# A graph layer on one core: high and low halves of edge rows and third-layer weights side by side, four banks of sums and four for the rest

## The chip, the cores and the metric

The program runs on one core of a Trainium2 chip. The metric is device time in microseconds, the median of several executions. TensorE multiplies, VectorE and ScalarE work elementwise, GpSimd issues indirect DMAs (gathers), SyncE issues plain ones. PSUM, where TensorE's results land, has eight banks of 128 x 512 fp32.

## What is computed

12,500 nodes of 256 features, 200,000 edges sorted by target. The layer normalises the nodes, adds to each node a relational graph convolution and a linear attention, normalises again, and adds a mixture of six experts of which each node uses its best two:

```python
xn = _layernorm(x)
x = x + gnn(xn, edges, types, weights) + mix(xn)          # 8 relations; 8 heads
f = _layernorm(x)
h1 = relu(einsum('bsd,edh->bseh', f, expert_w1) + expert_b1)
h2 = relu(einsum('bseh,ehf->bsef', h1, expert_w2) + expert_b2)
expert_out = einsum('bsef,efo->bseo', h2, expert_w3) + expert_b3
x = x + (the two best experts of expert_out, weighted)
```

All is fp32. Where the kernel uses the faster fp32r type it keeps accuracy by splitting a number into a high part (rounded to fp32r) and a low part (the rest), and adds three products: high by high, high by low, low by high.

## The kernel before

A first stage (to about 757 us) writes for each node and relation a row of `y_tab` (node features times the relation's weight) and the normalised nodes to DRAM. A second stage (757 to 909 us) sums the attention's keys over all nodes, four tiles of 128 nodes in each of nine steps, and begins with the edges of the first nodes. Then comes the main loop, which the change is about: 25 blocks ("supers") of four tiles of 128 nodes, the last of two. Iteration i runs the experts of block i and, between them, the edges, root product and attention of block i+1.

**Edges.** The edges of a tile lie in 17 tiles of 128 edges, taken in portions of 6, 6 and 5, so twelve portions (`PARTS`), 68 edge tiles, to a block. GpSimd gathers the 128 rows of an edge tile from `y_tab` into `ring` (`SLOTS` portions; `portion`, L1171). Portions 0 to 3 (`PLAIN`) are used as they come: VectorE makes a table `sel` that has an edge's weight where the edge's target is (`weighted`, L1387), and TensorE multiplies `sel` by the rows in plain fp32 (`aggregate`, L1725). For portions 4 to 11 ScalarE writes the high part of the weighted rows (`high`, `row_hi`, L1228), VectorE a 0/1 table `hot_r` (`one_hot`, L1396) and the low part (`low_rows`, `row_lo`, L1404), and TensorE multiplies the table by both, two products of 256 columns (L1731). `portion_used` counts portions that TensorE has consumed; it frees ring slots and tables. `AHEAD_W3` says ahead of which expert's third layer TensorE takes which portions, `SPLIT_AT` at which expert the halves of which portions are made.

**Sums.** `acc`, two banks, holds the four tiles' sums of 256 columns: root product (`root`), all portions, and attention (`close_sum`). VectorE adds them to x and takes statistics (`sums_and_statistics`), ScalarE the square root, VectorE the reciprocal (L1489) with which an iteration opens, and the scaling (`scales`).

**Items.** All other products go through six banks in turn. They are numbered in the order in which TensorE makes them, 48 to an iteration: queries, transposes, router, and for each expert first layer (`h1`), second layer (`h2`) and third layer (`w3`). Item k takes bank k modulo 6, and `give` makes TensorE wait until the engine that reads the item before it in that bank has emptied it:

```python
plan[kind, arg] = (i % NBANK, count0 + i + 1, eng, count[eng])
```

A hidden layer is two items of 512 columns, six products each. ScalarE reads one twice (high part L1241, ReLU in place L1242), VectorE takes the low part (`h_lo`, L1507) and so empties it. A third layer is two items of two tiles, 2 x 6 products of 256 columns; VectorE multiplies each tile by its gate and adds it to `y` (L1549), 256 columns an instruction. Before the first and after each expert's `h_lo`, VectorE does the tables and low rows of the coming portions; `drain` between two of its instructions makes the second see what the first wrote.

## Time and profile before

| | |
|---|---|
| median of 3 runs | 3102.13 us (3101.2 to 3102.83) |
| profiled execution | 3104.01 us, span 3102.5 us |
| busy, share of the span | PE 96%, DVE 71%, ACT 58%, POOL 56% |
| granted TensorE clock, mean | 0.981 |
| chain that ended last, by engine | POOL 32%, PE 30%, issue 10%, DVE 2% |

The page names engines PE (TensorE), DVE (VectorE), ACT (ScalarE), POOL (GpSimd). Shares of busy time are means over stages with different limits; GpSimd's 56% are made up of a first stage with almost nothing and a loop with a gather nearly all the time. The time between a gather's end and the next one's start counts as idle, "issue". Matmuls overlap in the records, so a product's price is read from start to start.

### The profile page before, as it was taken

Reading aid. Unit: us, or ns where it says so; the run is one execution under the profiler, and the core shown is the slowest. Engines: PE = TensorE matmul, PEld = TensorE weight load, DVE = VectorE, ACT = ScalarE, POOL = GpSimd, SP = SyncE. Lnnn points to the kernel's source line nnn. Section 1 sums busy time; section 2 is a strip of 40 time slices with the busy share of each in tenths; the row PEclk is TensorE's granted clock in tenths of the full one; section 3 lists DMA queues with packets and bytes.
Section 4 is the critical chain, followed back from the end, with each engine's and each line's share of the span. In section 5 each row is a group of like instructions: output and inputs, shape, how many; then the busy total and the mean of one; then the engine's idle time right before and its main releaser. Section 6 shows DMA issues by size and latency. Waiting matters only on the chain.

```text
span 3102.5 us, 47383 instructions
## 1 busy us (share of the span) xinstructions
PE 2989.9 (96%) x16807; PEld 2605.6 (84%) x16808; DVE 2187.5 (71%) x5304; ACT 1797.4 (58%) x3421; POOL 1734.2 (56%) x1696
## 2 busy tenths in 40 slices
PE   5999999997889999999999999999999999999998
PEld 4888888776678888888888888888888888888887
DVE  3479756422568877777788777778777777877775
ACT  3555555553356666566666666566656666666555
POOL 1000000001767777777777777777777777777750
PEclk8999999998989999999999999999999999999999
DMA  6676555555634344444433444443444444344430
GB/s 232 249 266 232 211 197 220 215 194 220 226 115 128 105 127 127 131 127 123 125 113 118 126 133 127 121 128 112 120 127 131 128 123 125 112 119 128 131 86 10
DMA packets 179834, 456.67 MB, mean 147 GB/s; under 512 B 46604, under 2 KB 104918, under 8 KB 159405
## 3 DMA queue, kind: packets, MB, share of 16 engines
q0 software_dynamic: 80352, 219.14, 24.4%
q1 hardware_dynamic: 97074, 232.64, 20.6%
q8 instruction: 134, 2.20, 0.3%
q10 hardware_dynamic: 2172, 1.85, 0.2%
q14 instruction: 102, 0.84, 0.1%
HBM read 296.01 MB, written 158.29 MB: 146 GB/s over the span
## 4 chain that ended last, share of the span: by engine, by line
POOL 32%; PE 30%; issue 10%; DVE 2%; ACT 1%; SPq 1%; DMA 0%; DVEq 0%; ACTq 0%; POOLq 0%
POOL ring L1171 32%; PE bank L1668 18%; PE acc L1725 4%; PE acc L1731 3%; PE acc L1740 1%; PE acc L1668 1%; DVE row_lo L1404 1%; PE bank L1815 1%; ACT row_hi L1228 1%; PE bank L1695 0%; DMA xk<-xt_tab 0%; DVE zv L1576 0%; PE bank L1830 0%; PE bank L1714 0%; PE bank L1781 0%
## 5 line engine op out<-in xcount | busy, mean ns | idle before, releaser
L1171 POOL DMA_INDIRECT ring<-y_tab,tab x1666 | 1719.7, 1032 | 534.4 <-issue 504.4
L1241 ACT ACTIVATE h_hi<-bank,bias_t 128x512 fp32r<-128x512 f32 (+1 forms) x600 | 408.1, 680 | 340.0 <-PE bank L1668 308.9
L1507 DVE TENSOR_TENSOR h_lo<-bank,h_hi 128x512 fp32r<-128x512 f32 (+1 forms) x600 | 387.6, 674 | 268.4 <-ACT bank L1242 266.0
L792 PE MATMUL yb<-wr_hi,xhl 128*128 128x512 f32 x1568 | 511.7, 399 | 31.3 <-ACT yst L353 25.2
L1228 ACT ACTIVATE row_hi<-ring,tab 128x256 fp32r<-128x256 f32 x1091 | 451.2, 498 | 74.3 <-issue 62.8
L1404 DVE SCALAR_TENSOR_TENSOR row_lo<-ring,tab,row_hi 128x256 fp32r<-128x256 f32 x1091 | 447.8, 477 | 45.7 <-ACT row_hi L1228 45.7
L353 ACT ACTIVATE yst<-yb 128x512 f32<-128x512 f32 x392 | 231.1, 596 | 321.9 <-PE yb L792 285.3
L1242 ACT ACTIVATE bank<-bank,bias_t 128x512 f32<-128x512 f32 (+1 forms) x600 | 387.2, 645 | 0.0
L792 PEld LDWEIGHTS yb<-wr_hi,xhl 128*128 128x128 f32 x1568 | 296.8, 189 | 104.6 <-ACT yst L353 26.1
L1668 PE MATMUL bank<-ew_hi,h_hi 128*128 128x256 f32 x1176 | 345.1, 293 | 1.9 <-DVE h_lo L1507 1.8
L1668 PE MATMUL bank<-ew_lo,h_hi 128*128 128x256 f32 x1176 | 330.3, 281 | 0.0
L1668 PE MATMUL bank<-ew_hi,h_lo 128*128 128x256 f32 x1176 | 329.6, 280 | 0.0
L792 PE MATMUL yb<-wr_lo,xhl 128*128 128x512 f32 x784 | 312.0, 398 | 0.0
L1163 POOL IOTA base_t<- 128x98 f32 x1 | 0.2, 224 | 551.5 <-POOLq L107 551.5
L1731 PE MATMUL acc<-row_hi,hot_r 128*128 128x256 f32 x1091 | 276.2, 290 | 30.5 <-DVE row_lo L1404 30.5
L1731 PE MATMUL acc<-row_lo,hot_r 128*128 128x256 f32 x1091 | 272.4, 286 | 0.0
L1725 PE MATMUL acc<-ring,sel 128*128 128x256 f32 x1150 | 264.4, 379 | 0.0
L1668 PE MATMUL bank<-h_hi,ew_hi 128*128 128x512 f32 (+1 forms) x600 | 243.6, 406 | 1.7 <-DVE h_lo L1507 1.7
L1731 PEld LDWEIGHTS acc<-row_hi,hot_r 128*128 128x128 f32 x1091 | 212.3, 195 | 37.2 <-DVE row_lo L1404 33.4
L1668 PE MATMUL bank<-h_hi,ew_lo 128*128 128x512 f32 (+1 forms) x600 | 238.6, 398 | 0.0
L1668 PE MATMUL bank<-h_lo,ew_hi 128*128 128x512 f32 (+1 forms) x600 | 238.6, 398 | 0.0
L1725 PEld LDWEIGHTS acc<-ring,sel 128*128 128x128 f32 x1150 | 214.1, 190 | 28.6
(274 smaller groups left out, 5849.5 us busy)
## 6 DMA issues: line engine op xcount, KB each, us to landing
y_tab<-yst SPq DMA_DIRECT2D x97, 1024.0 KB, 3.9
ring<-y_tab,tab POOLq DMA_INDIRECT x1666, 2.8
xt_tab<-xhl SPq DMA_DIRECT2D x25, 1024.0 KB, 3.9
xc<-xt_tab SPq DMA_DIRECT2D x25, 1024.0 KB, 5.4
x<-x_tab SPq DMA_DIRECT2D x49, 256.0 KB, 3.3
xs<-in_x SPq DMA_DIRECT2D x24, 512.0 KB, 6.0
x_tab<-xs SPq DMA_DIRECT2D x24, 512.0 KB, 5.0
out<-y SPq DMA_DIRECT2D x24, 512.0 KB
```

The lines of the kernel that those rows point to most:

```text
L353: act.activation(yst[:, h, 2 * b:2 * b + 2, :], yb[(YB * u + b) % 3][:, :].rearrange("p (r n) -> p r n", r=2), ACT.Copy).then_inc(y_ev, 1)
L792: last = pe.matmul(out_ap, a, b, start=(i == 0), stop=(i == len(parts) - 1))
L1171: pool.indirect_dma_start(out=out_ap, out_offset=None, in_=y_tab[:, :], in_offset=bass.IndirectOffsetOnAxis(ap=idx_ap, axis=0)).then_inc(s ...
L1228: last = act.activation(row_hi[:, p % BUFS, q, :], ring[:, p % SLOTS, q, :], ACT.Copy, scale=tab[:, n % 2, t, k, 2:3])
L1241: act.activation(dest[:, m, 0:W], b[:, 0:W], ACT.Relu, bias=bias)
L1242: act.activation(b[:, 0:W], b[:, 0:W], ACT.Relu, bias=bias).then_inc(h_set, 1)
L1404: last = dve.scalar_tensor_tensor(out=row_lo[:, p % SLOTS, q, :], in0=ring[:, p % SLOTS, q, :], scalar=tab[:, n % 2, t, k, 2:3], in1=row_h ...
L1507: gone(dve.tensor_tensor(lo_[:, m, 0:W], bank[plan[kind, (e, m)][0]][:, 0:W], hi[:, m, 0:W].bitcast(F32), ALU.subtract))
L1668: last = pe.matmul(out_ap, a, b, start=(begin and i == 0), stop=(not more and i == len(parts) - 1), skip_group_check=more)
L1725: last = pe.matmul(sums(t), sel[:, p % BUFS, q, :], ring[:, p % SLOTS, q, :], start=False, stop=False, skip_group_check=True)
L1731: last = pe.matmul(sums(t), hot_r[:, p % BUFS, q, :], half, start=False, stop=False, skip_group_check=True)
L1740: last = pe.matmul(sums(t), qf[:, k, t * NT:(t + 1) * NT], kw_sb[:, k, :], start=False, stop=(k == KC - 1), skip_group_check=True)
```

## The change

The two halves of a weighted edge row, of a third-layer weight and of a root weight stand next to each other in memory (`halves`, `w3`, `wqr`), and one product of 512 columns gives both halves' results side by side in a bank of its own. High by high and high by low are then one product, and low by high a second one of 256 columns. The two halves of a sum are added by VectorE. All portions are treated alike, so `sel` and `weighted` go. PSUM is divided anew: `acc` has four banks, one to a tile, and items have four banks; a third layer has four items, one to a tile, and an iteration 60 items. The ring has four slots, each free when the low rows are made (`lo_ready`). The gates and third-layer bias go through one fp32r product, with three copies of the gates in 96 rows.

```diff
-SLOTS, BUFS = 6, 2
+SLOTS, BUFS = 4, 2
-PLAIN = 4
-AHEAD_W3 = {0: (3,), 1: (4,), 2: (5, 6), 3: (7, 8), 4: (9, 10), 5: (11,)}
-SPLIT_AT = {0: (4,), 1: (5, 6), 2: (7, 8), 3: (9, 10), 4: (11,)}
+AHEAD_W3 = {0: (2,), 1: (3, 4), 2: (5, 6), 3: (7, 8), 4: (9, 10), 5: (11,)}
+SPLIT_AT = {0: (3, 4), 1: (5, 6), 2: (7, 8), 3: (9, 10), 4: (11, PARTS), 5: (PARTS + 1,)}
...
-            acc = psum(pc, "acc", (P, SUB * C))
-            NBANK = 6
+            acc = psum(pc, "acc", (P, SUB * 2 * C))
+            acc_parts = acc[:, :].rearrange("p (t h c) -> p t h c", t=SUB, h=2)
+            NBANK = 4
...
-                    items += [("w3", (e, i), "dve") for i in range(halves)]
+                    items += [("w3", (e, i), "dve") for i in range(nodes)]
...
+            def halves_free(eng, n, p):
+                if nth_portion(n, p) >= BUFS:
                     eng.wait_ge(portion_used, portions_before(n, p - BUFS) + 1)
...
-                    pool.wait_ge(portion_used, portions_before(n, p) - SLOTS + 1)
+                    if nth_portion(n, p) >= SLOTS:
+                        pool.wait_ge(lo_ready, nth_portion(n, p) - SLOTS + 1)
...
-                        dve.tensor_tensor(x1[:, 2 * h:2 * h + 2, :], acc[:, 2 * h * C:2 * (h + 1) * C].rearrange("p (t c) -> p t c", t=2),
-                                          x1[:, 2 * h:2 * h + 2, :], ALU.add).then_inc(x1_done, 1)
+                        two = slice(2 * h, 2 * h + 2)
+                        dve.tensor_tensor(x1[:, two, :], acc_parts[:, two, 0, :], x1[:, two, :], ALU.add)
+                        dve.drain()
+                        dve.tensor_tensor(x1[:, two, :], acc_parts[:, two, 1, :], x1[:, two, :], ALU.add).then_inc(x1_done, 1)
...
                         for h in range(T // 2):
-                            b = take(i, plan, "w3", (e, h))
-                            for t in (2 * h, 2 * h + 1):
-                                last = dve.scalar_tensor_tensor(out=y[:, t, :], in0=b[:, (t % 2) * C:(t % 2 + 1) * C],
...
+                            for part in range(2):
+                                for t in (2 * h, 2 * h + 1):
+                                    b = take(i, plan, "w3", (e, t)) if part == 0 else bank[plan["w3", (e, t)][0]]
+                                    last = dve.scalar_tensor_tensor(out=y[:, t, :], in0=b[:, part * C:(part + 1) * C],
+                                                                    scalar=gate[:, t, e:e + 1],
+                                                                    in1=(y if e or part else x1)[:, t, :],
+                                                                    op0=ALU.mult, op1=ALU.add)
+                                    if part:
+                                        gone(last)
+                                dve.drain()
+                            if h == 0 and len(coming) == 2:
                                 low_rows(i + 1, coming[0])
+                                one_hot(i + 1, coming[1])
...
+                    pe.wait_ge(lo_ready, nth_portion(n, p) + 1)
+                    for q, (t, k) in enumerate(tiles_of_portion(p)):
+                        last = pe.matmul(sums(t), hot_r[:, p % BUFS, q, :], halves[:, p % BUFS, q, :, :], start=False, stop=False,
+                                         skip_group_check=True)
...
+                        for t in range(T):
+                            b = give(i, plan, "w3", (e, t))
+                            nodes = slice(t * NT, (t + 1) * NT)
+                            for k in range(KC):
+                                pe.matmul(b[:, :], h2_hi[:, k, nodes], w3[:, e, k, :, :], start=(k == 0), stop=False,
+                                          skip_group_check=True)
+                                last = pe.matmul(b[:, 0:C], h2_lo[:, k, nodes], w3[:, e, k, 0, :], start=False,
+                                                 stop=(k == KC - 1), skip_group_check=True)
```

VectorE, an expert in the middle of an iteration (e = 2, after `h_lo` and the attention's `qf`); before:

```order
L1396 TENSOR_TENSOR hot_r<-iota_w,rel_w 128x768 [waits portion_used]
L1396 TENSOR_TENSOR hot_r<-iota_w,rel_w 128x640 [waits portion_used]
L1549 SCALAR_TENSOR_TENSOR y<-bank,gate,y 128x256 [waits items_full]
L1549 SCALAR_TENSOR_TENSOR y<-bank,gate,y 128x256
L1404 SCALAR_TENSOR_TENSOR row_lo<-ring,tab,row_hi 128x256 [waits hi_ready]
L1404 SCALAR_TENSOR_TENSOR row_lo<-ring,tab,row_hi 128x256 x5
L1549 SCALAR_TENSOR_TENSOR y<-bank,gate,y 128x256 [waits items_full]
L1549 SCALAR_TENSOR_TENSOR y<-bank,gate,y 128x256
L1404 SCALAR_TENSOR_TENSOR row_lo<-ring,tab,row_hi 128x256 [waits hi_ready]
L1404 SCALAR_TENSOR_TENSOR row_lo<-ring,tab,row_hi 128x256 x4
```

and now:

```order
L1397 TENSOR_TENSOR hot_r<-iota_w,rel_w 128x768 [waits portion_used]
L1554 SCALAR_TENSOR_TENSOR y<-bank,gate,y 128x256 [waits items_full] x2
L1554 SCALAR_TENSOR_TENSOR y<-bank,gate,y 128x256 x2
L1406 SCALAR_TENSOR_TENSOR halves<-ring,tab,halves 128x256 [waits hi_ready]
L1406 SCALAR_TENSOR_TENSOR halves<-ring,tab,halves 128x256 x5
L1397 TENSOR_TENSOR hot_r<-iota_w,rel_w 128x640 [waits portion_used]
L1554 SCALAR_TENSOR_TENSOR y<-bank,gate,y 128x256 [waits items_full] x2
L1554 SCALAR_TENSOR_TENSOR y<-bank,gate,y 128x256 x2
L1406 SCALAR_TENSOR_TENSOR halves<-ring,tab,halves 128x256 [waits hi_ready]
L1406 SCALAR_TENSOR_TENSOR halves<-ring,tab,halves 128x256 x4
```

Each pair of multiply-adds has become two pairs, with a drain behind each (drains are not shown), and the second table stands behind the first portion's low rows.

TensorE, the end of an iteration: the last expert's third layer (`ew2` by `h2`) and the queries of the next iteration (`xc`, `wqr`), with the numbers of the banks; before, from the third layer's second item on:

```order
L1668 MATMUL bank5<-ew2_hi,h2_hi 128x256 [waits dve_emptied]
L1668 MATMUL bank5<-ew2_lo,h2_hi 128x256
L1668 MATMUL bank5<-ew2_hi,h2_lo 128x256
...
L1668 MATMUL bank0<-xc,wqr_hi 128x512 [waits dve_emptied,xc_in]
L1668 MATMUL bank0<-xc,wqr_hi 128x512
...
L1668 MATMUL bank1<-xc,wqr_hi 128x512 [waits dve_emptied]
```

and now:

```order
L1808 MATMUL bank0<-ew2,h2_hi 128x512 [waits dve_emptied]
L1810 MATMUL bank0<-ew2,h2_lo 128x256
...
L1808 MATMUL bank1<-ew2,h2_hi 128x512 [waits dve_emptied]
L1810 MATMUL bank1<-ew2,h2_lo 128x256
...
L1808 MATMUL bank3<-ew2,h2_hi 128x512 [waits dve_emptied]
L1810 MATMUL bank3<-ew2,h2_lo 128x256
...
L1676 MATMUL bank0<-xc,wqr 128x512 [waits dve_emptied,xc_in]
L1676 MATMUL bank0<-xc,wqr 128x512 x5
L1676 MATMUL bank1<-xc,wqr 128x512 [waits dve_emptied]
```

The third layer was in banks 4 and 5 and is now in all four, 0 to 3; the queries follow in banks 0 and 1 as before.

## Rows read from the trace of the kernel before

**Rows 1.** Stretches of the loop: length, busy time (instructions) of each engine, clock

```profile
core 0: us, PE busy (x) PEld busy (x) DVE busy (x) ACT busy (x) POOL busy (x), PEclk, DMA share, GB/s
909.10:1529.00 619.90, 619.90 (x3736) 553.29 (x3735) 495.31 (x1275) 393.36 (x744) 478.31 (x465) 1.00 0.42 123
1529.00:2980.70 1451.70, 1435.89 (x8546) 1278.54 (x8546) 1131.64 (x2913) 891.46 (x1697) 1120.11 (x1089) 0.99 0.42 124
```

**Rows 2.** The reciprocal that opens an iteration: durations in ns, first and last start

```profile
L1489 DVE RECIPROCAL rstd_c<-std_c x25: 166/178/179, 909.0 to 3059.1; 128x4 f32<-128x4 f32 x24, 128x2 f32<-128x2 f32 x1
```

**Rows 3.** Waits of GpSimd, 909 to 2981: us in total, times, longest

```profile
POOL ring L1171 <- PE acc L1731: 1.4, 4, 0.5
```

**Rows 4.** Waits of VectorE, 909.1 to 2980.7: us in total, times, longest

```profile
DVE h_lo L1507 <- ACT bank L1242: 230.9, 220, 4.9
DVE sel L1387 <- PE acc L1725: 55.0, 23, 2.6
DVE row_lo L1404 <- ACT row_hi L1228: 42.5, 38, 4.2
DVE qf L1372 <- PE bank L1704: 25.6, 23, 1.1
DVE lg L1423 <- PE bank L1781: 22.6, 23, 1.0
DVE y L1549 <- PE bank L1668: 14.7, 27, 1.1
```

**Rows 5.** VectorE's groups, 909.1 to 2980.7: busy us, mean ns, idle before

```profile
L1404 DVE SCALAR_TENSOR_TENSOR row_lo<-ring,tab,row_hi 128x256 fp32r<-128x256 f32 x1035 | 424.8, 477 | 42.5 <-ACT row_hi L1228 42.5
L1507 DVE TENSOR_TENSOR h_lo<-bank,h_hi 128x512 fp32r<-128x512 f32 x552 | 361.2, 684 | 233.0 <-ACT bank L1242 230.9 <-issue 0.4
L1396 DVE TENSOR_TENSOR hot_r<-iota_w,rel_w 128x768 fp32r<-128x768 f32 (+1 forms) x184 | 159.9, 899 | 2.1
L1387 DVE TENSOR_SCALAR sel<-iota_w,rel_w,tab 128x128 f32<-128x128 f32 x529 | 142.6, 355 | 55.2 <-PE acc L1725 55.0 <-issue 0.2
```

**Rows 6.** VectorE in order of time: start, us from first start to last end

```profile
1481.18 0.87 DVE L1549 SCALAR_TENSOR_TENSOR y<-bank,gate,y 128x256 f32<-128x256 f32 x2
1482.14 1.29 DVE L1560 TENSOR_TENSOR y<-bank,y 128x512 f32<-128x512 f32 x2
...
1501.44 1.81 DVE L1396 TENSOR_TENSOR hot_r<-iota_w,rel_w 128x768 fp32r<-128x768 f32 x2
1503.33 0.87 DVE L1549 SCALAR_TENSOR_TENSOR y<-bank,gate,y 128x256 f32<-128x256 f32 x2
1504.12 2.46 DVE L1404 SCALAR_TENSOR_TENSOR row_lo<-ring,tab,row_hi 128x256 fp32r<-128x256 f32 x6
...
1524.40 0.75 DVE L1481 BATCH_NORM_STATS2 stats_c<-x 128x6 f32<-128x256 f32 x2
```

**Rows 7.** TensorE in order of time (same columns)

```profile
1503.98 0.28 PE L1668 MATMUL bank<-ew_lo,h_hi 128*128 128x256 f32 x1
1504.10 0.28 PE L1668 MATMUL bank<-ew_hi,h_lo 128*128 128x256 f32 x1
1504.22 0.40 PE L1668 MATMUL bank<-h_hi,ew_hi 128*128 128x512 f32 x1
1504.46 0.39 PE L1668 MATMUL bank<-h_lo,ew_hi 128*128 128x512 f32 x1
...
1531.58 2.75 PE L1725 MATMUL acc<-ring,sel 128*128 128x256 f32 x12
```

**Rows 8.** GpSimd in order of time (same columns; idle time before)

```profile
1500.25 0.95 POOL L1171 DMA_INDIRECT ring<-y_tab,tab  x1 [0.30 <-issue]
1501.50 2.57 POOL L1171 DMA_INDIRECT ring<-y_tab,tab  x1 [0.30 <-issue]
```

**Rows 9.** ScalarE's groups of the whole execution (columns as in 5)

```profile
L1241 ACT ACTIVATE h_hi<-bank,bias_t 128x512 fp32r<-128x512 f32 (+1 forms) x600 | 408.1, 680 | 340.0 <-PE bank L1668 308.9
L1228 ACT ACTIVATE row_hi<-ring,tab 128x256 fp32r<-128x256 f32 x1091 | 451.2, 498 | 74.3 <-issue 62.8
L1242 ACT ACTIVATE bank<-bank,bias_t 128x512 f32<-128x512 f32 (+1 forms) x600 | 387.2, 645 | 0.0
```

**Rows 10.** The stage with the keys (columns as in 1)

```profile
757.00:909.10 152.10, 118.80 (x598) 99.01 (x599) 90.98 (x198) 57.96 (x131) 102.47 (x95) 0.89 0.58 197
```

More of the change, by code:

```diff
@@ L967, in ffn_items @@
             def ffn_items(last):
-                halves = (LAST_T if last else SUB) // 2
+                halves, nodes = (LAST_T if last else SUB) // 2, LAST_T if last else SUB
                 items = [("rh", 0, "act")] + hidden_items("h1", 0) + [("lg", 0, "dve")]
@@ L1225, in high @@
                     act.wait_ge(rows_in[p % SLOTS], 16 * gathers(n, p))
-                    tables_free(act, n, p)
+                    halves_free(act, n, p)
                     for q, (t, k) in enumerate(tiles_of_portion(p)):
-                        last = act.activation(row_hi[:, p % BUFS, q, :], ring[:, p % SLOTS, q, :],
+                        last = act.activation(halves[:, p % BUFS, q, 0, :], ring[:, p % SLOTS, q, :],
                                               ACT.Copy, scale=tab[:, n % 2, t, k, 2:3])
@@ L1254, in iteration @@
                         hidden("h1", 0, m)
+                    if more:
+                        high(i + 1, 2)
                     act.wait_ge(d_ready, i + 1)
@@ L1266, in iteration @@
                         if e == 1:
-                            gone(act.activation(gate_t[:, 0:W], take(i, plan, "gt", 0)[0:8, 0:W], ACT.Copy))
-                        for p in SPLIT_AT.get(e, ()) if more else ():
+                            gone(act.activation(gate_t[:, 0:W], take(i, plan, "gt", 0)[0:GROWS, 0:W], ACT.Copy))
+                        for p in SPLIT_AT[e] if more else ():
                             high(i + 1, p)
@@ L1308, in _ @@
                         act.activation(w_hi[j][:, :, :, :], stage[j % 2][:, :, :, :], ACT.Copy).then_inc(w_hi_set, 1)
+                for p in range(BUFS):
+                    high(1, p)
                 for s in range(SUPER - 1):
@@ L1468, in gates @@
                     dve.drain()
-                    dve.tensor_tensor(gate[:, 0:T, :], hot[:, 0, 0:T, :], hot[:, 1, 0:T, :], ALU.add
-                                      ).then_inc(gate_ready, 1)
+                    dve.tensor_tensor(gate[:, 0:T, :], hot[:, 0, 0:T, :], hot[:, 1, 0:T, :], ALU.add)
+                    dve.drain()
+                    for h in range(2):
+                        dve.tensor_copy(gate3[:, 0:T, h * GH:h * GH + 8], gate[:, 0:T, :])
+                    dve.drain()
+                    dve.tensor_tensor(gate3[:, 0:T, 2 * GH:2 * GH + 8], gate[:, 0:T, :], gate3[:, 0:T, 0:8].bitcast(F32),
+                                      ALU.subtract).then_inc(gate_ready, 1)
                     dve.drain()
@@ L1518, in iteration @@
                                                ft_hi[:, k, 0:W].bitcast(F32), ALU.subtract))
+                    if more:
+                        low_rows(i + 1, 1)
                     low("h1", 0)
@@ L1602, in _ @@
                             if p and j == 0:
-                                (weighted if p - 1 < PLAIN else one_hot)(0, p - 1)
-                            if p > PLAIN and j == 2:
+                                one_hot(0, p - 1)
+                            if p and j == 2:
                                 low_rows(0, p - 1)
@@ L1684, in root @@
                         nodes = slice(t * NT, (t + 1) * NT)
-                        last = in_parts(sums(t), lambda k: xc[:, 0, k, nodes], lambda k: xc[:, 1, k, nodes],
-                                        lambda k: wqr_hi[:, 1, k, :], lambda k: wqr_lo[:, 1, k, :], more=True, begin=t % 2 == 0)
+                        for k in range(KC):
+                            pe.matmul(sums(t), xc[:, 0, k, nodes], wqr[:, :, 1, k, :], start=(k == 0), stop=False,
+                                      skip_group_check=True)
+                            last = pe.matmul(sums(t)[:, 0:C], xc[:, 1, k, nodes], wqr[:, 0, 1, k, :], start=False, stop=False,
+                                             skip_group_check=True)
                     return last
@@ L1720, in aggregate @@
                         return
[L1721 to L1732 removed]
+                    pe.wait_ge(lo_ready, nth_portion(n, p) + 1)
+                    for q, (t, k) in enumerate(tiles_of_portion(p)):
+                        last = pe.matmul(sums(t), hot_r[:, p % BUFS, q, :], halves[:, p % BUFS, q, :, :], start=False, stop=False,
+                                         skip_group_check=True)
                     last.then_inc(portion_used, 1)
@@ L1739, in close_sum @@
                         for k in range(KC):
-                            last = pe.matmul(sums(t), qf[:, k, t * NT:(t + 1) * NT], kw_sb[:, k, :],
+                            last = pe.matmul(sums(t)[:, 0:C], qf[:, k, t * NT:(t + 1) * NT], kw_sb[:, k, :],
                                              start=False, stop=(k == KC - 1), skip_group_check=True)
```

159 lines of the change are left out of this document (64 added, 95 removed).

## Prediction

> **What bounds the kernel now.** I read first the stretches of the main loop [rows 1], cut at the starts of the reciprocals that open each iteration (25 of them, 909.0 to 3059.1, [rows 2]; the 8th starts at 1529.0, the 24th at 2980.7). In the first seven iterations TensorE is busy for the whole 619.9 us, 88.6 us each. In the next sixteen an iteration takes 90.7 us and TensorE is idle for 1 us of each. What sets those is GpSimd: it issues 68 gathers for each block of 512 nodes, 1120.11/1089 = 1.03 us each and 0.30 us between two [rows 1, 8]; 68 x 1.33 = 90.6 us. It hardly ever waits for a free ring slot (1.4 us in all, [rows 3]), only for its own issue. So two engines stand within 2% of each other, and mostly the gathers decide: a change that only relieves TensorE has 2 us to win, in seven iterations.
>
> VectorE is the third. Over the 23 iterations from 909.1 to 2980.7 (90.07 us each) its waits sum to 392 us [rows 4], 17.0 each. The other 73.0 us are its own: instructions and the drains between them. What is added there is free only up to those 17 us.
>
> **TensorE.** The change puts the high and low halves side by side, so that one product streams 512 columns where two streamed 256. In [rows 7] a product of 256 columns holds the engine for 0.12 us (1503.98, 1504.10, 1504.22 in a row) and one of 512 for 0.235: the price goes by columns, not by instructions. Third layer, for one tile: before, 6 x 0.118 = 0.71 us; after, 2 x 0.235 + 2 x 0.118 = 0.71. Root the same. A split edge tile: 0.24 before, 0.235 after. A real gain is only where fp32 goes: the 23 edge tiles of portions 0 to 3 are plain fp32 now, twelve records in 2.75 us [rows 7], 0.43 us for a tile of two; they become 0.235, so 23 x 0.195 = 4.5 us less. The four b3 products, eight fp32 records now, lose about 1.4 us by the same prices. TensorE falls from 88.6 to some 82.5 us.
>
> **VectorE**, per iteration. The third layer's sums now come in two halves, so 24 more multiply-adds of 256 columns; and a drain stands between the halves. Before, a pair takes 0.79 us to the next instruction (1503.33 to 1504.12); with a drain behind it 0.96 (1481.18 to 1482.14) [rows 6]. Two pairs of 0.79 become four of 0.95: +2.2 us for an expert, +13.3 for six. Low rows for portions 0 to 3: 23 more at 424.8/1035 = 0.41 us, +9.4 [rows 5]. One-hot tables for four more portions, 159.9/184 = 0.87 each, +3.5; the 23 weighted tables go, 142.6/529 = 0.27 each, -6.2 [rows 5]. Two more adds out of the sums, each 0.68 (priced as the other 128x512 pair of operands from PSUM, [rows 5]) and a drain of 0.09: +1.5. Gates: three small operations and two drains, estimated from such neighbours at 0.7. Sum +22.2: VectorE's own work goes from 73.0 to 95.2 us, past both engines that now decide. This alone is +5 us an iteration.
>
> **ScalarE** gets 23 more high rows at 451.2/1091 = 0.41 us [rows 9], +9.5 on (393.36 + 891.46)/23 = 55.9 us [rows 1]: 65, covered.
>
> **GpSimd** keeps its 68 gathers. Its ring has 4 slots in place of 6, freed when the low rows are made, no longer when the product has run. I followed the releases through an iteration: portion p+4 may start when the low rows of p are done, takes 8 us, and is needed 35 us or more after its start, so the gathers stay ahead as long as VectorE is the slower of the two. But a gather that meets a VectorE instruction with two operands in SBUF is held: the one at 1501.50 took 2.57 us in place of 0.95, while two one-hot tables ran for 1.81 us [rows 6, 8]. By the Trainium skill (SBUF — State Buffer, "Who interferes with whom") such an instruction shuts out a GpSimd instruction that reads SBUF for as long as it runs; the page's further inference, that tensor_tensor leaves the making of descriptors alone, this row does not bear out. From the rows: the mean gather is 0.08 us over the undisturbed 0.95; low rows and one-hot tables grow from 45 x 0.41 + 8 x 0.87 = 25 us to 68 x 0.41 + 12 x 0.87 = 38. That makes 0.13 us, and 68 x 1.38 = 94 us. Near, but under VectorE.
>
> **The waits that VectorE keeps.** With 4 banks in place of 6 and 60 items in place of 48 an item waits for the one four places back. I laid one iteration out with the prices above (a hidden layer 12 x 0.235 = 2.8 us on TensorE, the third layer of an expert 2.8, a portion 1.4; ScalarE 1.33 for a half layer [rows 9]).
> Inside an expert: TensorE may start the next first layer only when VectorE has finished the third layer's second pair of tiles. From there 2.8 (first layer) + 2.8 (two portions) + 1.4 (two tiles) run before VectorE can take the first pair; VectorE has low rows, four h_lo and a table to do meanwhile, and waits 0.5 us in a plain expert, 0.8 where the denominators lie between, 1.9 where b3 also holds a bank and the spread follows.
> Between iterations: the queries take banks 0 and 1, which hold the last third layer's first pair. TensorE is through with that layer 2.9 us after VectorE's last h_lo; VectorE first makes one table (0.9), adds the sums and takes statistics (four adds of 0.68, four statistics in pairs of 0.75, [rows 5, 6], with drains about 5.1) and only then the first pair (1.9), 7.9 in all. TensorE stands for 5 us. Then queries 2.8, root 2.8, transposes about 0.9, router 1.4 and first layer 2.8 follow behind VectorE's last work instead of beside it, and VectorE waits some 5 us in three places (before ft_lo, and twice before the first h_lo). Today banks 0 and 1 are at that point held by the fifth expert's sums, emptied long before, so the queries start at once.
> Together about 9: 95.2 + 9 = 104 us.
>
> **Sum**, against the profiled execution (span 3102.5, time 3104.0; the median of the runs is 1.9 less): 23 iterations x (104.2 - 90.1) = +324. The 24th has portions for two tiles only and is not bound by VectorE: +4; the last +5 (six halves of 1.1, partly hidden). The stage with the keys, 757 to 909 [rows 10], gets low rows in four more of its steps at about 1 us each, two more adds and a split first portion: +7. 3104 + 340 = 3444; against the median **3440 us**.
>
> **Bounds.** From below: no waits at all, 95.2 an iteration, gives 3104 + 23 x 5.1 + 16 = 3237; half of them, 3340. From above: TensorE, idle for about a fifth, will not keep its clock. In the stage with the keys it was busy 118.8 of 152.1 us and was granted 0.89 of the full clock [rows 10], so part of that time at 1.2 GHz; in the loop, busy throughout, 0.99 to 1.00 [rows 1]. The pause before the queries lies on the chain. At 0.9 a fifth of TensorE's time is at half speed, some 8 us more; if 5 of them fall on the chain, 3560. **Range 3330 to 3560.**
>
> **Rivals.**
> No waits: the engines slide past each other and VectorE runs through: 3237. For it: today only 17 us of waits for all causes. Against it: the chain over four banks, which has no slack between iterations. 0.08.
> The gathers decide: holds grow more than VectorE's work, or four slots start a portion late. One portion (8 us) late in each iteration is 3440 + 190 = 3630; gathers at 94 us alone with VectorE under that, 3205. 0.07. By the rule of the Trainium skill cited above (SBUF — State Buffer, "Who interferes with whom") the holds are of this kind.
> Not slower: VectorE's added work fits into the time in which it now waits, and one mechanism would have to do it: drains and halves overlapping, so that the added 22.2 us come to under 17. Then gathers still give 90.6: 3100 to 3105, no change; and faster only if the loss of the 23 weighted tables also freed the gathers of their holds, 68 x 1.25 = 85 us and about 2985. Against it: 24 multiply-adds and 23 low rows alone are 22.7 us. 0.03, of it 0.02 for faster.
> My forecast: 0.82. About 0.2% is what a measurement here can tell from no change; slower by more than that has 0.97, same 0.01, faster 0.02.
>
> **What would show it.** After the change VectorE should be busy for over 85% of the loop, with an iteration near 104 us; TensorE near 80% with its longest idle time ahead of the queries, ended by VectorE's multiply-adds; the 512-column edge product at 0.235 us from start to start. GpSimd should wait for low rows. If the iteration is under 97 us, the waits are wrong; if VectorE is busy for under 88 us of it, its prices are; if GpSimd never waits, the gathers decide.

## The result and the profile after

The changed kernel takes 3589.07 us (median of 8 runs, 3578.31 to 3594.04), the kernel before 3102.48 us beside it (8 runs, 3096.12 to 3103.42). The ratio is 1.157, with a 95% interval of 1.1555 to 1.1583. The sign was right and the size was not: 487 us slower where 338 were forecast, 29 us above the top of the range. The profiled execution took 3588.63 us with a span of 3587.1, and was granted a mean clock of 0.931.

The reciprocals that open the iterations now start at 916.0, and the 24th starts at 3451.6. The 23 iterations between them take 110.24 us each (90.07 before, 104.2 forecast). The stretches below, of the kernel after, have the columns of [rows 1]; the second stretch is the 24th iteration.

```profile
916.00:3451.60 2535.60, 2093.90 (x9317) 1683.34 (x9317) 2089.29 (x4945) 1503.35 (x2968) 1587.57 (x1573) 0.92 0.35 102
...
3451.70:3543.60 91.90, 79.48 (x368) 64.19 (x366) 65.74 (x158) 45.20 (x82) 5.13 (x5) 0.95 0.06 18
```

The same 24th iteration before:

```profile
2980.70:3059.10 78.40, 77.38 (x454) 68.27 (x452) 48.19 (x121) 40.52 (x71) 18.83 (x20) 1.00 0.17 46
```

TensorE, idle for 1% of the loop before, is now idle for a sixth of the loop; GpSimd's gathers no longer set anything. VectorE is busy for 82% of the loop. What it waits for, in the 23 iterations of the kernel after (columns as in [rows 4]):

```profile
DVE h_lo L1513 <- ACT bank L1238: 156.7, 171, 2.1
DVE y L1554 <- PE bank L1810: 66.7, 102, 3.2
DVE ft_lo L1522 <- ACT ft_hi L1246: 44.1, 22, 2.3
DVE qf L1364 <- ACT bank L1214: 42.1, 38, 1.9
DVE qf L1381 <- PE bank L1715: 23.4, 23, 1.0
```

All its waits sum to 352 us, 15.3 an iteration. That leaves 95.0 us of work of its own (forecast: 95.2, and 9 of waits). The waits of the other two, of the same stretch:

```profile
PE bank L1676 <- DVE y L1554: 399.4, 154, 4.6
PE bank L1808 <- DVE h_lo L1513: 27.6, 25, 1.2
```

```profile
POOL ring L1165 <- DVE halves L1406: 505.2, 122, 11.2
POOL ring L1165 <- issue: 442.7, 1451, 0.9
```

Two engines wait for VectorE: TensorE for banks that its multiply-adds have not emptied (17.4 us an iteration), GpSimd for ring slots that its low rows have not freed (22 us; in [rows 3] this wait was 1.4 us in all). VectorE in turn waits for TensorE's results, directly or by way of ScalarE, which reads them first. That is a chain over the banks. VectorE's groups, with the columns of [rows 5]:

```profile
L1406 DVE SCALAR_TENSOR_TENSOR halves<-ring,tab,halves 128x256 fp32r<-128x256 f32 x1564 | 643.0, 478 | 19.8 <-issue 0.9
L1554 DVE SCALAR_TENSOR_TENSOR y<-bank,gate,y 128x256 f32<-128x256 f32 x1012 | 448.4, 479 | 95.3 <-PE bank L1810 66.7 <-issue 0.9
L1513 DVE TENSOR_TENSOR h_lo<-bank,h_hi 128x512 fp32r<-128x512 f32 x552 | 361.4, 685 | 160.4 <-ACT bank L1238 156.7
L1397 DVE TENSOR_TENSOR hot_r<-iota_w,rel_w 128x768 fp32r<-128x768 f32 (+1 forms) x276 | 250.8, 909 | 4.5 <-PE acc L1734 1.6 <-issue 0.4
```

1564 low rows in place of 1035, 276 tables in place of 184, at the mean durations of [rows 5]. The turn between two iterations, first on TensorE (columns as in [rows 7]; in brackets the idle time before, and what ended it):

```profile
1678.97 0.28 PE L1810 MATMUL bank<-ew,h_lo 128*128 128x256 f32 x1
1683.51 5.46 PE L1676 MATMUL bank<-xc,wqr 128*128 128x512 f32 x12 [4.25 <-DVE y L1554]
1688.76 0.63 PE L1694 MATMUL acc<-wqr,xc 128*128 128x512 f32 x1
...
1692.68 1.64 PE L1734 MATMUL acc<-halves,hot_r 128*128 128x512 f32 x6
...
1714.61 0.76 PE L1676 MATMUL bank<-h_hi,ew_hi 128*128 128x512 f32 x1 [3.21 <-DVE y L1554]
1715.17 0.63 PE L1676 MATMUL bank<-h_lo,ew_hi 128*128 128x512 f32 x1
1715.60 0.63 PE L1676 MATMUL bank<-h_hi,ew_lo 128*128 128x512 f32 x1
```

and on VectorE, with the second expert behind it:

```profile
1683.85 1.82 DVE L1554 SCALAR_TENSOR_TENSOR y<-bank,gate,y 128x256 f32<-128x256 f32 x4
1685.85 0.18 DVE L1495 RECIPROCAL rstd_c<-std_c 128x4 f32<-128x4 f32 x1 [0.18 <-issue]
...
1690.27 0.69 DVE L1364 SCALAR_TENSOR_TENSOR qf<-eq,bank 128x512 f32<-128x512 f32 x1 [1.87 <-ACT bank L1214]
1693.23 1.29 DVE L1522 TENSOR_TENSOR ft_lo<-bank,ft_hi 128x512 fp32r<-128x512 f32 x2 [2.27 <-ACT ft_hi L1246]
1694.43 2.46 DVE L1406 SCALAR_TENSOR_TENSOR halves<-ring,tab,halves 128x256 fp32r<-128x256 f32 x6
1698.98 0.69 DVE L1513 TENSOR_TENSOR h_lo<-bank,h_hi 128x512 fp32r<-128x512 f32 x1 [2.09 <-ACT bank L1238]
...
1729.23 0.48 DVE L1554 SCALAR_TENSOR_TENSOR y<-bank,gate,y 128x256 f32<-128x256 f32 x1 [1.70 <-PE bank L1810]
```

The pause ahead of the queries is where the prediction put it, 4.25 us, ended by VectorE's multiply-adds. What it did not put into its sum is the next number: the twelve queries take 5.46 us, from one start to the next (1688.76 - 1683.51) / 12 = 0.44 us each, where the edge products of 512 columns behind them take 0.24. TensorE ran at the lower of its two clocks after the pause: from 1683.5 to 1689.0 it was granted 0.50 of the full clock, from 1692.6 to 1694.4 all of it. So it does behind the next pause, 3.21 us: 0.43 us from 1715.17 to 1715.60, granted 0.50 from 1714.6 to 1719.8.

### The profile page after: what moved, and what is told of

The parts are those of the page before. It is cut to its first block, busy times and chain, and to the rows that moved or that the text cites. A ratio compares the mean times of both kernels' runs of the same rounds, so it can differ in the third digit from the quotient of the medians.

```text
span 3587.1 us, 43185 instructions
## 1 busy us (share of the span) xinstructions
PE 3027.2 (84%) x13667; PEld 2443.4 (68%) x13668; DVE 2683.7 (75%) x6119; ACT 2034.6 (57%) x3997; POOL 1701.6 (47%) x1696
## 4 chain that ended last, share of the span: by engine, by line
PE 33%; DVE 32%; DVEq 7%; issue 3%; ACT 2%; DMA 0%; SPq 0%; ACTq 0%
PE bank L1676 19%; DVE halves L1406 10%; DVE y L1554 8%; PE acc L1734 7%; DVEq L1560 5%; DVE hot_r L1397 4%; DVE h_lo L1513 3%; PE bank L1808 2%; PE acc L1694 1%; PE bank L1706 1%; DVE x L1484 1%; DVE ft_lo L1522 1%; PE bank L1810 1%; DVE x L1482 1%; DVEq L1483 1%
## 5 line engine op out<-in xcount | busy, mean ns | idle before, releaser
L1406 DVE SCALAR_TENSOR_TENSOR halves<-ring,tab,halves 128x256 fp32r<-128x256 f32 x1666 | 685.0, 478 | 27.1 <-ACT halves L1224 7.0
L1224 ACT ACTIVATE halves<-ring,tab 128x256 fp32r<-128x256 f32 x1666 | 684.6, 497 | 19.8 <-PE acc L1734 19.7
L1554 DVE SCALAR_TENSOR_TENSOR y<-bank,gate,y 128x256 f32<-128x256 f32 x1078 | 477.4, 479 | 100.9 <-PE bank L1810 69.9
L1734 PE MATMUL acc<-halves,hot_r 128*128 128x512 f32 x1666 | 433.4, 404 | 25.4 <-DVE halves L1406 25.4
L1808 PE MATMUL bank<-ew,h_hi 128*128 128x512 f32 x1176 | 430.0, 403 | 29.2 <-DVE h_lo L1513 29.0
L1734 PEld LDWEIGHTS acc<-halves,hot_r 128*128 128x128 f32 x1666 | 315.8, 193 | 97.2 <-DVE halves L1406 27.6
L1676 PE MATMUL bank<-ft_hi,ew_hi 128*128 128x512 f32 (+1 forms) x600 | 256.3, 427 | 123.2 <-DVE y L1554 123.2
L1810 PE MATMUL bank<-ew,h_lo 128*128 128x256 f32 x1176 | 330.4, 281 | 0.0
L1808 PEld LDWEIGHTS bank<-ew,h_hi 128*128 128x128 f32 x1176 | 221.1, 188 | 92.7 <-DVE h_lo L1513 45.3
L1397 DVE TENSOR_TENSOR hot_r<-iota_w,rel_w 128x768 fp32r<-128x768 f32 (+1 forms) x294 | 267.2, 909 | 4.6 <-PE acc L1734 1.6
```

Source lines behind the costliest of these rows:

```text
L1224: last = act.activation(halves[:, p % BUFS, q, 0, :], ring[:, p % SLOTS, q, :], ACT.Copy, scale=tab[:, n % 2, t, k, 2:3])
L1397: dve.tensor_tensor(hot_r[:, p % BUFS, 0:size, :], iota_w[:, :].unsqueeze(1).to_broadcast([P, size, NT]), rel_w[:, n % 2, t, k:k + size].u ...
L1406: last = dve.scalar_tensor_tensor(out=halves[:, p % BUFS, q, 1, :], in0=ring[:, p % SLOTS, q, :], scalar=tab[:, n % 2, t, k, 2:3], in1=hal ...
L1554: last = dve.scalar_tensor_tensor(out=y[:, t, :], in0=b[:, part * C:(part + 1) * C], scalar=gate[:, t, e:e + 1], in1=(y if e or part else ...
L1676: last = pe.matmul(out_ap, a, b, start=(begin and i == 0), stop=(not more and i == len(parts) - 1), skip_group_check=more)
L1734: last = pe.matmul(sums(t), hot_r[:, p % BUFS, q, :], halves[:, p % BUFS, q, :, :], start=False, stop=False, skip_group_check=True)
```

## The experiments

The ratios are to runs of the kernel before on the same chip; each time is the median of two to ten runs. Of each kernel I read the mean iteration over the same 23, and VectorE's waits in it; "own" is the rest. Before: 90.07 us, own 72.8, waits 17.3 (the prediction left out some short ones and had 73.0 and 17.0). After: 110.24, 95.0, 15.3.

| kernel | time, us | ratio to before, 95% interval | iteration | own | waits | clock in the loop |
|---|---|---|---|---|---|---|
| third_alone | 3182.69 | 1.0255 (1.0225 to 1.0284) | 93.35 | 85.1 | 8.3 | 0.99 |
| third_four_banks | 3446.56 | 1.1105 (1.1073 to 1.1137) | 104.44 | 86.1 | 18.4 | 0.97 |
| before_four_banks | 3100.19 | 0.999 (0.9979 to 1.0) | 89.89 | 72.8 | 17.1 | 0.99 |
| edges_alone | 3225.71 | 1.0393 (1.0363 to 1.0424) | 95.05 | 80.9 | 14.2 | 0.96 |
| one_half | 3325.92 | 1.072 (1.0691 to 1.0748) | 99.05 | 83.5 | 15.5 | 0.95 |
| root_first | 3488.45 | 1.124 (1.1207 to 1.1273) | 105.97 | 95.0 | 10.9 | 0.94 |
| root_first_fill | 3465.80 | 1.1171 (1.1142 to 1.1199) | 104.73 | 94.8 | 10.0 | 0.99 |
| fill_queries | 3567.51 | 1.1503 (1.1484 to 1.1522) | 109.34 | 94.8 | 14.5 | 0.94 |
| fill_experts | 3532.63 | 1.1393 (1.1374 to 1.1412) | 107.50 | 94.8 | 12.7 | 0.97 |
| fill_both | 3497.34 | 1.1267 (1.1248 to 1.1287) | 106.35 | 94.7 | 11.7 | 0.99 |
| before_tables_apart | 3097.84 | 0.9982 (0.997 to 0.9994) | 89.75 | 75.1 | 14.7 | 0.99 |

### The third layer alone, with six banks and with four; four banks alone

third_alone is the kernel before with the third layer of the change (four items, multiply-adds in two halves); third_four_banks is that with four banks for the items; before_four_banks is the kernel before with four banks and nothing else.

```diff
-                    items += [("w3", (e, i), "dve") for i in range(halves)]
+                    items += [("w3", (e, i), "dve") for i in range(nodes)]
...
+                                pe.matmul(b[:, :], h2_hi[:, k, nodes], w3[:, e, k, :, :], start=(k == 0), stop=False,
+                                          skip_group_check=True)
...
-            NBANK = 6
+            NBANK = 4
```

> The third layer alone side by side, with six banks and two banks of sums as before. By VectorE's own work: 73.0 + 13.3 = 86.3 us an iteration, under the gathers' 90.6, so little is lost: an iteration of 90.5 to 95 us, 3110 to 3220 us in all. If the third layer's extra adds cost by themselves what the whole change cost (13 us straight on the chain), an iteration of 103 us and about 3400.

> The same with four banks for the items (two banks of PSUM stay empty). The chain over four banks, my theory for the waits, gives pauses of TensorE between experts and before the queries, 5 to 9 us over the run with six banks: 96 to 103 us an iteration, 3240 to 3400 in all. If the banks don't matter, within 1% of the run with six.

> The kernel before with four banks for its items and nothing else changed. VectorE's own work stays 73 us. If the banks cost by themselves, pauses of TensorE push it over the gathers: 94 to 100 us an iteration, 3200 to 3340. If four banks hurt only together with the third layer's four items and its extra work, under 1%: 3100 to 3135.

VectorE's own work rises by 12.3 us an iteration with the third layer alone; the prediction had 13.3. With six banks there is little chain: 93.35 us, TensorE busy for 2077 of the 2147 us. What ends the 8.3 us of waits that VectorE keeps there was not followed. Four banks in the kernel before cost nothing (89.89). The two together cost 11.1 us more than the third layer alone, where 5 to 9 were expected, and TensorE, which with six banks waited 1.0 us in all for multiply-adds, waits here as it does after the change (third_four_banks, waits of TensorE):

```profile
PE bank L1672 <- DVE y L1551: 263.0, 161, 3.5
```

263.0 / 23 = 11.4 us an iteration. So neither the number of banks nor the four items alone makes the chain; the two together do, a third layer that fills every bank there is. It also brings VectorE more work, and that this work with four banks is enough, however many items there are, is a rival; one_half below answers it.

### The edges alone

The changed kernel with the third layer of before (two items of two tiles, one half each).

```diff
-                            for part in range(2):
-                                for t in (2 * h, 2 * h + 1):
-                                    b = take(i, plan, "w3", (e, t)) if part == 0 else bank[plan["w3", (e, t)][0]]
+                            b = take(i, plan, "w3", (e, h))
+                            for t in (2 * h, 2 * h + 1):
```

> The changed kernel with the third layer as before (three products of 256 columns into half a bank, 24 items an expert less, one multiply-add a tile); edges, root, sums and four banks as changed. VectorE's own work 95.2 - 13.3 = 81.9 us, TensorE 82.5 and pauses, gathers 90.6 to 94: an iteration of 92 to 97 us, 3130 to 3260. If the edges' part carried the loss, 103 us or more and 3400.

(The change of this run takes away two items an expert, twelve an iteration, not the 24 an expert of the expectation.) Own work 80.9, +8.1 us. But 95.05 us is neither that nor TensorE's time. GpSimd hardly waits in this kernel; first its stretch, then its waits:

```profile
917.80:3103.90 2186.10, 1991.47 (x10432) 1679.31 (x10432) 1807.72 (x4394) 1490.19 (x2969) 1705.87 (x1560) 0.96 0.39 117
```

```profile
POOL ring L1165 <- issue: 472.5, 1550, 0.5
POOL ring L1165 <- DVE halves L1406: 8.0, 10, 4.2
```

1705.87 / 1560 = 1.094 us for a gather and 472.5 / 1550 = 0.305 behind it: 68 x 1.40 = 95.1 us, the whole iteration. The rival "the gathers decide" is what happens here, at the price given in the prediction (94 us). The hold itself, on GpSimd and on VectorE:

```profile
1513.37 0.96 POOL L1165 DMA_INDIRECT ring<-y_tab,tab  x1 [0.30 <-issue]
1514.63 2.86 POOL L1165 DMA_INDIRECT ring<-y_tab,tab  x1 [0.30 <-issue]
1517.79 0.94 POOL L1165 DMA_INDIRECT ring<-y_tab,tab  x1 [0.30 <-issue]
```

```profile
1514.22 2.45 DVE L1406 SCALAR_TENSOR_TENSOR halves<-ring,tab,halves 128x256 fp32r<-128x256 f32 x6
1516.59 2.48 DVE L1513 TENSOR_TENSOR h_lo<-bank,h_hi 128x512 fp32r<-128x512 f32 x4
```

The gather that starts during six low rows (two operands in SBUF) takes 2.86 us and ends 0.8 us behind them; the one during `h_lo`, with one operand in PSUM, takes 0.94. The Trainium skill (SBUF — State Buffer, "Who interferes with whom") says that a VectorE instruction with two inputs in SBUF contends with a GpSimd instruction that reads SBUF, and that one with at most one such input, outside its 2-port modes, does not; the rows agree. In the full change VectorE is slower than these gathers, and they are hidden.

### One half of the third layer's sums

The changed kernel without the second pair of multiply-adds: it leaves the low part of the third-layer weights out of the result.

```diff
-                            for part in range(2):
+                            for part in range(1):
```

> The changed kernel whose VectorE leaves out the second half of the third layer's sums (24 multiply-adds and 12 drains an iteration; the output lacks the low half of these weights). All banks and products stay. If VectorE's own work sets the time, 13 us an iteration less than 110.2, or a little more since banks come free earlier: 95 to 97, 3240 to 3290. If the chain over the banks with the clock sets it without VectorE, 5 us at most: 3460 and more.

Own work falls by 11.5 us, the iteration by 11.2, and the waits stay (15.5). So VectorE's work is on the chain in full, and its waits are not the remainder of something else. The time, 3326 us, is above the 3240 to 3290 expected: what the run leaves out is twelve pairs with their drains, and 12 x 0.96 by [rows 6] is 11.5 us, not 13. On the rival above: this run has as many multiply-adds as edges_alone, the same edges and four banks, and four items in place of two. TensorE waits for the multiply-adds 229.1 us by 23, or 10.0 us an iteration, in place of 96.1, or 4.2, and the iteration is 4.0 us longer, 2.6 of it VectorE's own work (drains). By how much the items count is not read from this, since in edges_alone the gathers set the pace; the 24th iteration, which has few gathers, shows it. From its reciprocal to the next it takes 78.5 us before, 79.1 in edges_alone, 84.4 here and 91.9 after the change, and 78.2 in third_alone with six banks. On four banks the four items cost 5.2 us, 1.5 of it VectorE's own work (drains), and the second half of the multiply-adds 7.5 more: both count.

### The root ahead of the queries, and fillers between experts

root_first makes TensorE take the root product, which needs only the sums, while it waits for the queries' banks. root_first_fill adds products of zeros in the pauses between experts, which hold TensorE busy and change no value. (They are 12 + 15 + 2 + 3 x 8 = 53 an iteration, 1272 in the trace for 24 iterations, not the 45 that the expectations here and below say.)

```diff
-                        queries(i, plan)
+                        pe.wait_ge(xc_in, 16 * (i + 2))
                         root(i, plan)
+                        queries(i, plan)
```

> The changed kernel with the root product ahead of the queries, so that TensorE works in the pause before them. If the pause costs its place on the chain and its half clock, 4 to 5 us an iteration less than the changed kernel's 110.2: 105 to 106.5, 3470 to 3500 in all. If only the place counts and not the clock, 2.9 us less: 3520. If VectorE's own work sets the time and the pause is not on the chain, no change: 3589.

> The run with the root ahead of the queries (3488), and in TensorE's remaining pauses products of a table of zeros with weights, 45 to an iteration at 0.235 us, which add zero to the sums: they hold the clock and change no result. If the clock behind the pauses costs the waits, some 2 to 4 us an iteration less: 3390 to 3440. If only the order of the chain counts, the products can at best change nothing and where they are too many they delay: 3488 to 3540.

The root ahead gives 4.3 us an iteration; VectorE's waits fall by 4.4. The queries of root_first on TensorE:

```profile
1556.02 3.00 PE L1676 MATMUL bank<-xc,wqr 128*128 128x512 f32 x12 [1.23 <-DVE y L1554]
```

Twelve in 3.0 us in place of 5.46, after a pause of 1.23 in place of 4.25. Two things have changed at once, place and clock, so this run cannot divide the 4.3. The fillers bring the clock from 0.94 to 0.99 and give 1.2 us more, below the 2 to 4 that I expected. From this alone I took the clock between experts to be worth about 1 us.

### Fillers in the changed kernel itself

Twelve zero products ahead of the queries; 53 an iteration between the experts; both. The order of the work stays that of the change.

```diff
+                        pe.wait_ge(x1_done, 2 * i + 2)
+                        for _ in range(12):
+                            pe.matmul(sums(0), still[:, :], w3[:, 0, 0, :, :], start=True, stop=True, skip_group_check=True)
                         queries(i, plan)
...
+                        fill({1: 12, 2: 15, 3: 2}.get(e, 0))
                         hidden("h2", e)
+                        fill({1: 8, 3: 8, 4: 8}.get(e, 0))
                         hidden("h1", e + 1)
```

> The changed kernel, with twelve products of zeros (a table of zeros by third-layer weights, 512 columns, into the first bank of the sums, which the root product writes anew) ahead of the queries, in the pause in which TensorE waits for VectorE. They are there to let the queries find the clock at its upper level: in the changed kernel they run at 0.439 us from one to the next, in the kernel with the root ahead at 0.238. Theory A (the low clock at the queries is on the chain, 12 x 0.2 us): the queries run at 0.24, the iteration falls from 110.2 by about 2.4 us and the time from 3589 to about 3535. Rival B (the queries are hidden, since VectorE has other work until their results are late; what the kernel with the root ahead won it won by the root's place): the queries run at 0.24 all the same, the time stays within 10 us of 3589. Rival C (twelve products are not enough to raise the clock or they delay the queries): queries stay at 0.43 or start later, time 3589 to 3600.

> The changed kernel, with 45 products of zeros an iteration in the pauses between experts (12 ahead of the second expert's second layer, 15 ahead of the third's, 2 ahead of the fourth's, 8 ahead of the first layers of experts 2, 4 and 5), added to a sum. Theory A (the clock between experts counts little, as with the root ahead, where fillers gave 1.2 us an iteration): time falls by 20 to 30 us, from 3589 to about 3565. Rival B (each of the pauses lies on the chain over four banks, so that layers at 0.24 in place of 0.33 to 0.35 us give 2 to 4 us an iteration): 3500 to 3540. Rival C (the fillers themselves take TensorE's time on the chain): same or slower, 3589 to 3620.

> Both kinds of fillers in the changed kernel. If the clock is on the chain at the queries (2.4 us an iteration) and between experts (about 1 us), the iteration goes from 110.2 to about 106.7 and the time from 3589 to about 3510, with the granted clock near 0.98 in the loop; then 3.5 of the 6 us of waits that were forecast too few are the clock, and the rest the order of work over four banks. If the clock is not on the chain, the granted clock rises as much and the time stays at 3570 to 3590, and the whole miss is the order of work.

The single runs came out the other way round from what I expected. The queries' fillers give 0.9 us an iteration, 22 us in all, between theory A and rival B; those between experts 2.7, as their rival B had it. Both together give 3.9, and 3497 us where 3510 were expected. TensorE at the turn in fill_both:

```profile
1558.19 3.06 PE L1772 MATMUL acc<-ew,still 128*128 128x512 f32 x12 [1.38 <-DVE x L1486]
1561.11 2.96 PE L1678 MATMUL bank<-xc,wqr 128*128 128x512 f32 x12
```

The queries start 2.4 us ahead of the reciprocal (1563.48), about as they do after the change (1683.51 and 1685.85), and end 2.5 us sooner. With the queries' fillers, VectorE's gaps from the reciprocal to the denominators, summed from the records, fall by 2.2 us; those from there to the last `qf` rise by 1.6, most of it (1.2) in the second expert. The same expert in fill_both, on VectorE, and TensorE's work ahead of its third layer:

```profile
1597.24 2.47 DVE L1515 TENSOR_TENSOR h_lo<-bank,h_hi 128x512 fp32r<-128x512 f32 x4
1599.96 0.19 DVE L1371 TENSOR_SCALAR rden<-bank 128x32 f32<-128x32 f32 x1 [0.25 <-PE bank L1708]
...
1602.36 0.82 DVE L1399 TENSOR_TENSOR hot_r<-iota_w,rel_w 128x640 fp32r<-128x640 f32 x1 [1.00 <-PE acc L1736]
1605.53 0.48 DVE L1556 SCALAR_TENSOR_TENSOR y<-bank,gate,y 128x256 f32<-128x256 f32 x1 [2.34 <-PE bank L1821]
```

```profile
1597.97 1.95 PE L1708 MATMUL bank<-ksum_h,qf 128*128 128x4 f32 x16 [0.54 <-DVE h_lo L1515]
1599.78 4.58 PE L1736 MATMUL acc<-halves,hot_r 128*128 128x512 f32 x12
```

VectorE waits 0.25 + 1.00 + 2.34 = 3.6 us here. The clock is 0.99 over the loop, but not in this place: from 1597.97 to 1604.55 it was 0.74, and the twelve products of two portions take 4.58 us. After the change itself the same twelve took 3.01 us (granted clock 1.00 from 1723.2 to 1728.3):

```profile
1725.04 3.01 PE L1734 MATMUL acc<-halves,hot_r 128*128 128x512 f32 x12
```

So the clock fell behind the sixteen small products of the denominators. In fill_both that is so in 16 of the 23 iterations, in fill_queries in 18, after the change in 3; VectorE's waits in the second expert are 3.5, 3.4 and 2.3 us on average. The fillers gave clock at one place and lost part of it at another. Fill_both has six iterations in which the granted clock was 1.00 from end to end. Two neighbours, one with and one without (columns as in [rows 1]):

```profile
2199.50:2304.20 104.70, 99.94 (x473) 80.24 (x472) 90.69 (x216) 65.34 (x130) 68.25 (x69) 1.00 0.36 107
2304.20:2410.40 106.20, 101.42 (x473) 81.28 (x472) 90.62 (x216) 65.25 (x130) 67.91 (x69) 0.98 0.36 106
```

The six take 104.9 us on average (104.7 to 105.2), with 10.1 us of waits. The second expert of the first of these two:

```profile
2237.22 0.83 DVE L1399 TENSOR_TENSOR hot_r<-iota_w,rel_w 128x640 fp32r<-128x640 f32 x1
2239.73 0.48 DVE L1556 SCALAR_TENSOR_TENSOR y<-bank,gate,y 128x256 f32<-128x256 f32 x1 [1.68 <-PE bank L1821]
```

With 0.25 ahead of `rden` and 0.23 behind the first multiply-add VectorE waits 2.2 us in it. That much is order, not clock.

### Tables made by tensor_scalar, in the kernel before

```diff
-                    dve.tensor_tensor(hot_r[:, p % BUFS, 0:size, :], iota_w[:, :].unsqueeze(1).to_broadcast([P, size, NT]),
-                                      rel_w[:, n % 2, t, k:k + size].unsqueeze(2).to_broadcast([P, size, NT]), ALU.is_equal)
+                    for q in range(size):
+                        dve.tensor_scalar(hot_r[:, p % BUFS, q, :], iota_w[:, :], rel_w[:, n % 2, t, k + q:k + q + 1], None,
+                                          ALU.is_equal)
```

> The kernel before with the 0/1 tables made one edge tile at a time by tensor_scalar (one operand in SBUF and a scalar, 0.27 us) in place of one tensor_tensor a portion (two operands, 0.87 for 5.6 tiles): 45 x 0.27 - 7 = 5 us more work for VectorE, within its 17 us of waits. If instructions with two operands in SBUF hold the gathers and these set the pace, the mean gather falls from 1.03 towards 0.99 us and the iteration from 90.6 towards TensorE's 88.6: 3060 to 3090. If they don't, 3100 or a little more.

The mean gather went from 1598.41 / 1553 = 1.029 us to 1591.36 / 1553 = 1.025. The expectation failed: taking the tables' second operand away frees almost nothing of the mean. The records show why. A gather beside such a table is hardly held, one beside low rows is held for longer (each gather with VectorE's work beside it):

```profile
1037.40 1.06 POOL L1171 DMA_INDIRECT ring<-y_tab,tab  x1 [0.30 <-issue]
1036.78 1.74 DVE L1397 TENSOR_SCALAR hot_r<-iota_w,rel_w 128x128 fp32r<-128x128 f32 x8
2193.49 3.25 POOL L1171 DMA_INDIRECT ring<-y_tab,tab  x1 [0.30 <-issue]
2193.46 2.46 DVE L1405 SCALAR_TENSOR_TENSOR row_lo<-ring,tab,row_hi 128x256 fp32r<-128x256 f32 x6
```

Of the gathers that meet only tables in their first 0.95 us, 68 took 1.65 us on average before (longest 2.58) and 110 take 0.99 here (longest 1.08); of those that meet only low rows, 203 took 1.17 and 186 take 1.46. So these tables, with one operand in SBUF, hold little (each is also short, 0.30 us, but so is a low row, 0.48), and the low rows hold more than before, which nearly cancels it; why they hold more was not followed. The time is 0.2% lower, about what a measurement can tell from no change; no other kernel of this study came out below the one before by so much.

## Why the prediction was wrong, step by step

**Right.** The price by columns: 512 columns side by side cost 0.24 us, so the form of the products won TensorE nothing. VectorE's own work: 95.0 us for 95.2; its parts run by themselves gave +12.3 (13.3 forecast) and +8.1 (8.9), so the sum is in part luck: the parts add up to 20.4, the whole change to 22.2. The holds of the gathers, as far as they could be seen (edges_alone). The place of the longest pause, what ends it, and the boundary's 5 us: in fill_both, VectorE's gaps from the reciprocal to the gates are 5.3 us on average (7.2 in the change itself, with the low clock). The stage with the keys: +7.0 for +7.

**Mis-sized: the waits that VectorE keeps**, "Together about 9", with 104.2 us for an iteration. They were 15.3, and the iteration 110.24. 6.0 us by 23 are 139 of the 145 us by which the profiled execution missed. The term that failed is the clock, which the sum put at nothing. Fill_both divides the 6.0:

- *The clock, some 5 us an iteration.* The prediction had this mechanism (TensorE idle for a fifth would not keep its clock, 5 us on the chain) but only as its upper bound, and left it out of the sum. It comes with the pauses: 399 us of TensorE's waits are in 154 pauses; behind the long ones the queries run at 0.44 us, and the second layers of the second and third expert at 0.31 and 0.41 on average, in place of 0.24. Fillers gave back 3.9 us an iteration, 90 us in all; the six iterations of fill_both at a granted clock of 1.00 take 104.9 us, 5.3 less than the changed kernel. No kernel was held at 1.00 throughout, so the 5.3 is an estimate from these six. It also worked in a place that I had not named: most of what the fillers won (2.7) was between experts, not ahead of the queries.
- *The order of the work, the rest: some 0.7 us.* The six iterations are that much above the 104.2 forecast, with waits of 10.1 for 9. The walk gave the second expert 0.8 us, "where the denominators lie between". With the clock up VectorE waits 2.2 us there: ahead of its third layer TensorE makes sixteen small products of the denominators, which take 2 us (in the records 1597.97 to 1599.92), two portions and four transposes of gates, and the walk had no gates. That the miss sits there is read from these traces; no run took it away.

**Wrong: the 24th iteration**, "+4, not bound by VectorE". It took 91.9 us, 13.5 more. The reason given holds: GpSimd and the portions have little to do in it. What I overlooked is that the chain over the banks needs neither. From the 24th reciprocal to the 25th third_alone takes 78.2 us and edges_alone 79.1, as before the change; third_four_banks takes 88.9. So some 10 of the 13.5 us are the full third layer on four banks, and the same walk that gave an iteration 9 us of waits should have been made for this one. It is not the clock: in fill_both, with a granted clock of 1.00, this iteration still takes 91.5 us. What the other 3 us are was not followed. The last one, forecast at +5, did not change (43.4 and 43.5 us behind the last reciprocal).

**The sum again:** 23 x (110.24 - 90.07) = 464, the 24th +13.5, start +7, end 0: 484.5, the difference of the two spans (3587.1 - 3102.5 = 484.6).

**The sign that it named.** VectorE busy for over 85% of the loop: it was 82%, since waits came to 14% (the rest lies between its instructions); GpSimd waits for low rows, as named; TensorE's 80% came out as 83%, of which part is products at half speed.

## What to carry to other kernels

When a change makes a busy TensorE wait, put the slower products behind each pause into the sum, not into the upper bound: here the lost clock was some 5 of the 6 us missed in each iteration. Look at the clock place by place: a mean of 0.99 hid a stretch at 0.74 that VectorE waited for. Count how many buffers a step fills against how many there are: four banks cost nothing here, a third layer of four items cost 3.3 us an iteration with six banks, and both together 14.4. When a time is saved at one place of a chain, read the next wait behind it: 2.2 us gained at the queries were 0.9 at the end of the iteration, as the clock fell in the second expert instead.

## What the runs showed of the hardware

TensorE's products of 512 columns run at two speeds: 0.24 us from start to start when it was busy before, 0.44 after a pause of 4.25 us; products of zeros in the pause bring back 0.24 (2.96 us for twelve queries). The Trainium skill (TensorE: Matmul & The Clock Gate, "HAM oscillation — how this bites in real kernels") describes such a loop, where each wait makes the next products start at the lower clock; the rows here agree, with waits for banks in place of waits for DMAs. The clock also fell with only a short pause: behind one of 0.54 us and sixteen products of 4 columns, twelve products took 4.58 us. That work without any use made this kernel 2.6% faster (3589 to 3497 us) I had not expected to be so much.

A GpSimd gather, 0.95 us undisturbed, took 2.86 us when six low rows ran beside it, and up to 3.25 in before_tables_apart; beside tables of tensor_scalar, with one operand in SBUF, at most 1.08. Over the loop that is little: the mean rose from 1.03 to 1.09 us with 38 us in place of 25 of such VectorE work an iteration (the prediction's proportion gave 0.13 over 0.95; worked out again, 0.08 x 38 / 25 is 0.12, and 1.07).
